# A graph kernel on one core: source numbers as 16-bit values in PSUM, and by-product tiles every sixth and seventh turn

## The chip, the cores and the metric

The kernel runs on one core of one Trainium2 chip. The metric is the device time of one execution, in microseconds (us). Engines are named as in the profile: PE is TensorE (PEld its weight loads), DVE VectorE, ACT ScalarE, POOL GpSimd, SP SyncE.

## What is computed

A graph of 3125 nodes with 64 features and 103125 edges (sorted by target node) passes four layers; each is added to its input and normalised. The third layer is the one that the change works on:

```python
for l in range(3):
    m = relu(concatenate([x[src], edge_attr]) @ msg_W[l] + msg_b[l])
    aggr = segment_sum(m, dst, n) * inv_cnt
    x = l2norm(relu(concatenate([aggr, x]) @ agg_W[l] + agg_b[l]))
    if l < 2:
        edge_attr = relu(concatenate([x[src], x[dst], edge_attr]) @ edge_W[l] + edge_b[l])
```

`x[src]` is a gather of one row for each of 103125 edges. The other layers are an attention layer, and two propagations over the adjacency counts.

## The kernel before, in words

The edges are cut into T = 202 tiles of 512 (128 partitions x J = 4). The nodes are NB = 25 blocks of 128. `setup_phase` turns the indices into numbers on chip: `G.src_f` holds each edge's source number as f32, `G.node_number` the number of each node, one column for each of the 25 blocks. After setup come the attention layer, a propagation, the three edge stages, and a last propagation.

**The three edge stages** are calls of `edge_phase` with the tags A, B and C. A has no edge update (L = 0) and also turns the adjacency counts (`counts`); B and C update the edge features of the layer before (L = 1). In each stage five engines run the same software pipeline, written by `pipeline`: in turn t an engine runs its list of steps, each for tile t minus the step's lag, in the order of the list. Turns come in rounds of R; a `Fori` loop has one round as its body, with prologue and tail written out. R is also the number of buffers of the rings (`rows`, `index`, `featT` and so on). R is 7 in A and 8 in B and C.

**Two ways to x[src].** For most tiles POOL fetches the rows: `gather` issues J = 4 indirect DMAs (L1410), each for 128 edges, after `index_ok` (ACT copied the indices, L1533) and after the message of the tile R places before is done (`msg_pre`). The last tile of each round goes *by product*: no gather, but 25 one-hot matrices times the node rows in bf16.
- `spread_sources` (PE, L1669) writes the 512 source numbers to all partitions of `ps_src`, by four f32 products with the identity.
- `compare` in A and `compare_mixed` in B and C (DVE, L1450 and L1472) make a one-hot for each of the 25 blocks, 128x512 bf16, by comparing `ps_src` with `G.node_number`. `cuts` spreads the 25 over the turns of a round: 3 or 4 a turn in A, 5 in each of five turns (`BUSY`) in B and C.
- `pick` and `pick_mixed` (PE, L1691 and L1713) multiply each one-hot with the node rows, four products a block, into `ps_g`.
- `collect` and `collect_mixed` (DVE, L1457 and L1481) sum the three parts. In B and C the picked rows are then turned on PE (`turn_picked`, L1721), copied by ACT (`evacuate_picked`, L1540) and enter the update as one more product (L1633).

The other steps of a tile: `turn` (PE: transposes into `ps_t`), `evacuate` (ACT, L1547 and L1552), `update` (PE, L1628 and L1629), `add_sources` (DVE, L1437, waits for the gathered rows in B and C), `relu_new`, `turn_new` (PE, L1643), `evacuate_new` (ACT, L1568), `messages` (PE, L1652), `add_message` (DVE, L1495, waits for the gathered rows in A), `scatter` (PE, L1664), `add` (DVE, L1503). `build` (DVE, L496 and L1425) prepares the target one-hots. In A `widen_counts` (ACT, L1581), `turn_counts` (PE, L1730) and `keep_counts` (ACT, L1589) turn four blocks of counts a turn, in the first 25 rounds.

On PE in stage A the order in a turn is `turn`, `messages`, `scatter`, `turn_counts`, `pick`, `sources`. On DVE the compares are the last steps of a turn. The two lines that say what goes by product, and how many are skipped by POOL:

```python
by_product = lambda q: (parts is not None and q == R - 1) or (mixed is not None and q == TURNS - 1)
    def gather(t, q, i):
        if by_product(q):
            return
```

## Time and profile before

| what | value |
|---|---|
| median of 3 runs | 4477.39 us (4476.77 to 4479.55) |
| the profiled execution, own time | 4476.62 us |
| its span in the trace | 4474.9 us |
| PE, DVE, POOL busy | 82%, 75%, 63% of the span |
| granted TensorE clock, mean | 0.924 |

The page divides the span into 40 slices:

```profile
PE   2888888888596777777778888889878888888877
DVE  5788888888755777777757777778757777877665
ACT  0555555555222444444423333333333333333320
POOL 0777777777102777777746777777737777777600
PEclk9899999999697999999978999999969999999979
```

A slice is 112 us. Attention fills slices 2 to 10, stage A 13 to 20, stage B 22 to 29, stage C 30 to 37; between and behind them lie the projections and the propagations. A digit is the busy share in tenths; the gaps between POOL's gathers are not in its row.

### The profile page before, as it was taken

The page shows a single profiled execution, that of the slowest core. Times are in us where ns is not written, and L with a number is a line of the kernel's source. Part 1 is how long each engine was busy: PE and PEld are TensorE (multiplying, and loading weights), DVE is VectorE, ACT ScalarE, POOL GpSimd, SP SyncE. Part 2 cuts the span into 40 slices and gives each one's busy share as a digit, 9 for nine tenths or more (in the row PEclk, how much of TensorE's full clock was granted, in tenths as well). Part 3 has the DMA queues.
Part 4 walks back from the last instruction along what each step waited for, and adds up shares of the span by engine and source line. Part 5 has one row for each costly group of instructions (what it writes and reads, how often), then busy time and mean ns, then how long its engine had stood idle before and what let it go on. Part 6 is the DMA issues. An engine that isn't in the chain of part 4 may idle for free. (4 is left out here: it accounts for less than half of the span.)

```text
span 4474.9 us, 117290 instructions
## 1 busy us (share of the span) xinstructions
PE 3659.0 (82%) x33211; PEld 3218.9 (72%) x33211; DVE 3346.2 (75%) x9922; ACT 1730.9 (39%) x5922; POOL 2824.9 (63%) x2950
## 2 busy tenths in 40 slices
PE   2888888888596777777778888889878888888877
PEld 1677777777495666666657888888868888888777
DVE  5788888888755777777757777778757777877665
ACT  0555555555222444444423333333333333333320
POOL 0777777777102777777746777777737777777600
PEclk9899999999697999999978999999969999999979
DMA  1222222222001333333325444444433333333200
GB/s 28 36 35 34 35 34 34 34 34 33 13 2 33 99 99 100 100 97 100 100 68 134 126 127 125 128 126 126 124 94 88 85 85 86 87 85 85 67 1 9
DMA packets 397531, 328.62 MB, mean 73 GB/s; under 512 B 189041, under 2 KB 347048, under 8 KB 397370
## 3 DMA queue, kind: packets, MB, share of 16 engines
q0 software_dynamic: 93440, 143.92, 15.1%
q1 hardware_dynamic: 301322, 182.28, 14.3%
q8 instruction: 77, 1.26, 0.1%
q10 hardware_dynamic: 2608, 0.46, 0.1%
q14 instruction: 84, 0.69, 0.1%
HBM read 251.63 MB, written 74.75 MB: 73 GB/s over the span
## 5 line engine op out<-in xcount | busy, mean ns | idle before, releaser
L586 POOL DMA_INDIRECT s_rows<-table,s_index x808 | 780.3, 966 | 246.9 <-issue 220.9
L1087 PE MATMUL ps_p<-parts,adj 128*128 128x192 bf16 (+1 forms) x3750 | 335.3, 250 | 65.5 <-DVE parts L1165 62.8
L1087 PEld LDWEIGHTS ps_p<-parts,adj 128*128 128x128 fp8e4 x3750 | 322.2, 118 | 78.6 <-issue 41.0
L707 ACT ACTIVATE s_away<-iota_p,src_neg 128x128 f16<-128x128 f16 x808 | 255.3, 386 | 0.0
L769 PE MATMUL ps_counts<-s_ohkey,s_ohsrc 128*128 128x500 f16 x808 | 217.1, 393 | 41.5 <-issue 41.0
L615 DVE TENSOR_SCALAR s_ohkey<-iota_key,s_key 128x500 f16<-128x500 f16 x808 | 242.8, 361 | 0.0
L751 PE MATMUL ps_turned<-iota_key,iota_p 128*128 128x256 f16 x1212 | 179.4, 288 | 38.2 <-PEq L134 38.2
L636 DVE TENSOR_TENSOR adj<-adj,ps_counts 128x500 f32 x202 | 134.2, 664 | 52.1 <-issue 51.1
L751 PEld LDWEIGHTS ps_turned<-iota_key,iota_p 128*128 128x128 f16 x1212 | 125.0, 103 | 55.6 <-issue 38.3
L727 ACT ACTIVATE s_mdiag<-stack_id,s_mcol 80x20 f32<-80x20 f32 x202 | 62.5, 310 | 207.8 <-DVE s_mcol L642 207.8
L1410 POOL DMA_INDIRECT e_rows0C<-table_c,e_index0C x104 | 99.6, 958 | 67.4 <-ACT e_index3C L1533 36.0
L769 PEld LDWEIGHTS ps_counts<-s_ohkey,s_ohsrc 128*128 128x128 f16 x808 | 73.1, 107 | 95.4 <-issue 53.2
L1410 POOL DMA_INDIRECT e_rows0B<-src_table,e_index0B x104 | 99.4, 956 | 65.8 <-ACT e_index3B L1533 34.4
L810 PEld LDWEIGHTS ps_sums<-s_oh,s_msg 128*69 128x69 f32 x1616 | 135.9, 151 | 1.5 <-DVE acc L682 0.6
L1410 POOL DMA_INDIRECT e_rows0A<-src_table,e_index0A x116 | 109.5, 944 | 43.4 <-issue 32.9
L642 DVE TENSOR_REDUCE s_mcol<-ps_masked 80x1 f32<-80x512 f32 x202 | 136.0, 673 | 0.6 <-PE ps_masked L787 0.4
L810 PE MATMUL ps_sums<-s_oh,s_msg 128*69 128x20 f32 x1616 | 133.7, 219 | 0.5 <-DVE acc L682 0.5
L712 ACT ACTIVATE s_ohsrc<-s_away 128x512 f16<-128x512 f16 x202 | 127.2, 630 | 17.0
L1410 POOL DMA_INDIRECT e_rows4A<-src_table,e_index4A x116 | 109.6, 945 | 37.5 <-issue 36.0
L1410 POOL DMA_INDIRECT e_rows3A<-src_table,e_index3A x116 | 109.9, 947 | 35.4 <-issue 30.2
L1410 POOL DMA_INDIRECT e_rows5A<-src_table,e_index5A x116 | 109.8, 946 | 35.4 <-issue 33.8
L1410 POOL DMA_INDIRECT e_rows2A<-src_table,e_index2A x116 | 109.5, 944 | 35.5 <-issue 33.7
(999 smaller groups left out, 13525.2 us busy)
## 6 DMA issues: line engine op xcount, KB each, us to landing
s_rows<-table,s_index POOLq DMA_INDIRECT x808
adj<-turned_counts SPq DMA_DIRECT2D x25, 400.0 KB
s_ea<-in_edge_attr_dram SPq DMA_DIRECT2D x201, 32.0 KB
e_ea0A<-in_edge_attr_dram SPq DMA_DIRECT2D x29, 128.0 KB
e_ea1A<-in_edge_attr_dram SPq DMA_DIRECT2D x29, 128.0 KB
e_ea2A<-in_edge_attr_dram SPq DMA_DIRECT2D x29, 128.0 KB
e_ea3A<-in_edge_attr_dram SPq DMA_DIRECT2D x29, 128.0 KB
e_ea4A<-in_edge_attr_dram SPq DMA_DIRECT2D x29, 128.0 KB
```

Of the source, the lines that this page charges most:

```text
L586: pool.indirect_dma_start(rows[q][:, j, :], None, table0, bass.IndirectOffsetOnAxis(ap=index[q][:, j:j + 1], axis=0)).then_inc(rows_in[q], 16)
L615: ins = dve.tensor_scalar(ohkey[q][j][:, :], G.iota_key[:, :], key[:, bass.ds(t, 1), j], None, ALU.is_equal)
L636: dve.tensor_tensor(window, window, ps_a[:, 0:S.NB * W], ALU.add).then_inc(adj_ok, 1)
L642: dve.reduce_max(mcol[q][:, :], ps_m[0:H * W, :], axis=AX.X).then_inc(mcol_ok, 1)
L707: ins = act.activation(away[q][:, j, :], G.iota_p[:, :], ACT.Abs, bias=G.src_neg[:, bass.ds(t, 1), j])
L712: act.activation(ohsrc[q][:, :, :], away[q][:, :, :], ACT.Relu, bias=1.0, scale=-1.0).then_inc(src_ok, 1)
L727: act.activation(mdiag[q][:, :], G.stack_id[0:H * W, :], ACT.Identity, scale=mcol[q][:, 0:1]).then_inc(mdiag_ok, 1)
L751: pe.matmul(out, G.iota_p[:, :], G.iota_key[:, 0:columns], start=True, stop=True)
L769: ins = pe.matmul(ps_a[:, 0:S.NB * W], ohsrc[q][:, j, :], ohkey[q][j][:, :], start=(j == 0), stop=(j == J - 1))
L810: ins = pe.matmul(ps_w[0:C0 + 1, 0:W], msg[q][:, j, :], oh[q][:, j, :], start=(j == 0), stop=(j == J - 1))
L1087: ins = pe.matmul(ps[n % NPS][:, 0:n_cols], weights[:, b, m * P:(m + 1) * P], parts[(k - 1) % 2][:, b, 0:n_cols], start=(b == 0), stop=(b ...
L1410: pool.indirect_dma_start(rows[q][:, j, :], None, table, bass.IndirectOffsetOnAxis(ap=index[q][:, j:j + 1], axis=0)).then_inc(rows_in[q], 16)
```

## The change

- `ps_src` becomes f16 (one bank), `src_now` f16; `spread_sources` uses four f16 transposes with a new identity `ident_h`. Source and node numbers are shifted by half of the node count (1600), so that they are whole numbers within plus and minus 2048. Setup makes `src_h` and `ident_h` by two more DVE instructions.
- R is 6 in stage A and 7 in B and C: every sixth and every seventh tile goes by product.
- `turn_counts` handles up to 5 blocks a turn in place of 4 (`PERC`), in 25 rounds of 6.
- In A PE's order in a turn becomes `turn`, `pick`, `scatter`, `messages`, `turn_counts`, `sources`. In B and C ACT's `evacuate_picked` moves from the front of its turn behind the other steps.
- `pipeline` leaves the loop at round `stop` and enters a second loop (`S.late`) behind it, where the tail was written out before.

```diff
+        self.half = self.NP // 2
...
+def pipeline(eng, n, stages, ring=4, windows=None, stop=None, S=None):
...
+    lead = 1 + -(-max(lag for lag, _ in stages) // ring)
+    lead = max(lead, 2)
...
-    last = stop or (n - 1) // ring
-    for t in range(2 * ring):
+    def rounds(first, last):
+        with eng.Fori(first, last) as i:
+            for q0 in range(ring):
+                turn(i, q0)
+    last = (n - 1) // ring
+    for t in range(lead * ring):
...
-    with eng.Fori(2, last) as i:
-        for q0 in range(ring):
-            turn(i, q0)
+    if stop:
+        rounds(lead, stop)
+        for t in range(ring * stop, ring * min(stop + lead, last)):
+            turn(t // ring, t % ring)
+        if stop + lead < last:
+            S.late = True
+            rounds(stop + lead, last)
+            S.late = False
...
+        rounds(lead, last)
...
-                pool.iota(G.node_number[:, :], [[P, S.NB]], base=0, channel_multiplier=1, allow_small_or_imprecise_dtypes=True).then_inc(iotas, 1)
+                pool.iota(G.node_number[:, :], [[P, S.NB]], base=-S.half, channel_multiplier=1, allow_small_or_imprecise_dtypes=True).then_inc(iotas, 1)
...
+                link(dve.tensor_scalar(G.src_h[:, 0:S.T, :], src_f[:, :, :], -float(S.half), None, ALU.add))
...
+                link(dve.tensor_copy(G.ident_h[:, :], G.ident[:, :]))
...
-        R = 7 if counts else 8 if mixed else 6
+        R = 6 if counts else 7 if mixed else 6
...
-            ps_src, ps_g = pb("ps_src"), [pb(f"ps_g{k}") for k in (0, 1)]
-            src_now = sb("e_src_now", [P, J], F32)
+            ps_src = ctx.enter_context(nc.psum_tensor("ps_src" + tag, [P, 1024], F16))
...
+            src_now = sb("e_src_now", [P, J], F16)
...
-            LAST, BUSY = TURNS - 1, 5
+            LAST, BUSY = TURNS - 1, min(TURNS - 2, 5)
...
-            ps_src, ps_g = pb("ps_src"), [pb(f"ps_g{k}") for k in (0, 1)]
-            src_now = sb("e_src_now", [P, J], F32)
+            ps_src = ctx.enter_context(nc.psum_tensor("ps_src" + tag, [P, 1024], F16))
...
+            src_now = sb("e_src_now", [P, J], F16)
...
+            PERC = -(-S.NB // R)
...
+            wide = three(lambda q: sb(f"e_wide{q}", [P, PERC, P], BF16))
+            turned_u8 = ring(lambda q: sb(f"e_turned{q}", [P, PERC * P], mybir.dt.uint8))
+            ps_c = ctx.enter_context(nc.psum_tensor("ps_c" + tag, [P, -(-PERC // 4) * 512], F32))
...
-            group = lambda q: (4 * q, min(4 * q + 4, S.NB))
-            unturned = lambda t: not (isinstance(t, int) and t >= S.NB * R)
+            group = lambda q: (S.NB * q // R, S.NB * (q + 1) // R)
+            unturned = lambda t: not (S.late or isinstance(t, int) and t >= S.NB * R)
...
-            assert S.NB * S.NP % CHUNKS == 0
+            CHUNK = -(-S.NB * S.NP // CHUNKS)
...
-                        n = S.NB * S.NP // CHUNKS
...
+                        n = S.NB * S.NP - CHUNK * i if isinstance(i, int) and i == CHUNKS - 1 else CHUNK
+                        sp.dma_start(reload[1][:, bass.ds(i * CHUNK, n)], reload[0][:, bass.ds(i * CHUNK, n)]).then_inc(reloaded, 16)
...
-                        ins = dve.tensor_scalar(hot[b][:, :, :].rearrange("p j e -> p (j e)"), ps_src[:, :], G.node_number[:, b:b + 1], None, ALU.is_equal)
+                        ins = dve.tensor_scalar(hot[b][:, :, :].rearrange("p j e -> p (j e)"), ps_src[:, 0:CH], G.node_number[:, b:b + 1], None, ALU.is_equal)
...
-                        ins = dve.tensor_scalar(place[b][:, :, :].rearrange("p j e -> p (j e)"), ps_src[:, :], G.node_number[:, b:b + 1], None, ALU.is_equal)
+                        ins = dve.tensor_scalar(place[b][:, :, :].rearrange("p j e -> p (j e)"), ps_src[:, 0:CH], G.node_number[:, b:b + 1], None, ALU.is_equal)
...
-                            act.copy(src_now[:, :], G.src_f[:, bass.ds(t + R, 1), :].rearrange("p o j -> p (o j)")).then_inc(src_taken, 1)
+                            act.copy(src_now[:, :], G.src_h[:, bass.ds(t + R, 1), :].rearrange("p o j -> p (o j)")).then_inc(src_taken, 1)
...
-                pipeline(act, S.T, ([(2, evacuate_picked)] if mixed else []) + [(0, take_index)] + halves(stages + [(message_at, relu_message)], lead) +
...
+                         ([(2, evacuate_picked)] if mixed else []) + ([(4, widen_counts), (6, keep_counts)] if counts else []), TURNS, stop=stop, S=S)
...
-                        ins = pe.matmul(ps_src[:, j * P:(j + 1) * P], src_now[:, j:j + 1].broadcast_to([P, P]), G.ident[:, :], start=True, stop=True)
+                        ins = pe.transpose(ps_src[:, j * P:(j + 1) * P], src_now[:, j:j + 1].broadcast_to([P, P]), G.ident_h[:, :])
...
-                         ([(1, pick), (0, sources)] if parts is not None else []) +
-                         ([(1, pick_mixed), (0, sources_mixed), (0, turn_picked)] if mixed else []), TURNS, stop=stop)
+                ordered = halves(stages + [(messages_at, messages), (scatter_at, scatter)])
...
+                    ordered = [(turn_at // 2, turn), (1, pick), (scatter_at // 2, scatter), (messages_at // 2, messages)]
+                pipeline(pe, S.T, ordered + ([(3, turn_counts)] if counts else []) + ([(0, sources)] if parts is not None else []) +
+                         ([(1, pick_mixed), (0, sources_mixed), (0, turn_picked)] if mixed else []), TURNS, stop=stop, S=S)
...
+        G.ident_h = sb("ident_h", [P, P], F16)
...
-            G.src_f, G.node_number = esb("src_f", [P, S.T + 8, J], F32), esb("node_number", [P, S.NB], F32)
+            G.src_f, G.node_number = esb("src_f", [P, S.T, J], F32), esb("node_number", [P, S.NB], F32)
+            G.src_h = esb("src_h", [P, S.T + 8, J], F16)
```

**POOL in stage A**, the rows of one written-out round and the next one's start (`e_rowsK` is buffer K of the ring, x4 the four gathers of a tile). Before:

```order
L1410 DMA e_rows0A<-src_table,e_index0A 128x64 x4
L1410 DMA e_rows1A<-src_table,e_index1A 128x64 x4
L1410 DMA e_rows2A<-src_table,e_index2A 128x64 x4
L1410 DMA e_rows3A<-src_table,e_index3A 128x64 x4
L1410 DMA e_rows4A<-src_table,e_index4A 128x64 x4
L1410 DMA e_rows5A<-src_table,e_index5A 128x64 x4
```

With the change:

```order
L1427 DMA e_rows0A<-src_table,e_index0A 128x64 x4
L1427 DMA e_rows1A<-src_table,e_index1A 128x64 x4
L1427 DMA e_rows2A<-src_table,e_index2A 128x64 x4
L1427 DMA e_rows3A<-src_table,e_index3A 128x64 x4
L1427 DMA e_rows4A<-src_table,e_index4A 128x64 x4
```

A round of POOL was six tiles of gathers, with the seventh tile skipped; it is five, with the sixth skipped.

**PE in stage A**, one turn (`ps_t` transposes of the edge features, `ps_m` messages, `ps_w` scatter, `ps_c` counts, `ps_g` picks; of these one block of three and the last, or five, are shown). Before, then with the change:

```order
L1613 MATMUL ps_tA<-ident,e_ea2A 128x128
L1614 MATMUL ps_tA<-ident,e_ea2A 128x128
L1652 MATMUL ps_mA<-weights,e_featT_2A 128x128 x2
L1664 MATMUL ps_wA<-e_oh1A,e_msg1A 64x20 x4
L1730 MATMUL ps_cA<-ident_bf,e_wide0A 128x128 x4
L1691 MATMUL ps_g0A<-node_partsA,e_hot7A 128x192 x2
L1691 MATMUL ps_g1A<-node_partsA,e_hot7A 128x192 x2
L1691 MATMUL ps_g0A<-node_partsA,e_hot8A 128x192 x2
```

```order
L1630 MATMUL ps_tA<-ident,e_ea3A 128x128
L1631 MATMUL ps_tA<-ident,e_ea3A 128x128
L1708 MATMUL ps_g0A<-node_partsA,e_hot13A 128x192 x2
L1708 MATMUL ps_g1A<-node_partsA,e_hot13A 128x192 x2
L1708 MATMUL ps_g0A<-node_partsA,e_hot14A 128x192 x2
L1708 MATMUL ps_g1A<-node_partsA,e_hot14A 128x192 x2
L1708 MATMUL ps_g0A<-node_partsA,e_hot15A 128x192 x2
L1708 MATMUL ps_g1A<-node_partsA,e_hot15A 128x192 x2
L1708 MATMUL ps_g0A<-node_partsA,e_hot16A 128x192 x2
L1708 MATMUL ps_g1A<-node_partsA,e_hot16A 128x192 x2
L1681 MATMUL ps_wA<-e_oh2A,e_msg2A 64x20 x4
L1669 MATMUL ps_mA<-weights,e_featT_3A 128x128 x2
```

The picks stood behind messages, scatter and counts; they stand now between the transposes and the messages that need ACT's copy of those transposes.

## Rows read from the trace of the kernel before

**Rows 1.** The page: busy time of the engines over the whole span.
```profile
PE 3659.0 (82%) x33211; PEld 3218.9 (72%) x33211; DVE 3346.2 (75%) x9922; ACT 1730.9 (39%) x5922; POOL 2824.9 (63%) x2950
```

**Rows 2.** Stretches (attention, A, B, C): busy PE, PEld, DVE, ACT, POOL; PEclk, DMA, GB/s.
```profile
117.00:1150.00 1033.00, 912.99 (x7212) 728.07 (x7212) 894.83 (x3814) 592.93 (x2204) 774.32 (x804) 0.94 0.21 34
...
1425.00:2310.00 885.00, 650.53 (x6476) 558.07 (x6475) 636.42 (x1364) 399.57 (x979) 657.74 (x696) 0.96 0.38 97
...
2366.00:3277.00 911.00, 805.34 (x7602) 749.55 (x7601) 697.33 (x1686) 292.88 (x1056) 683.80 (x708) 0.95 0.45 125
...
3334.00:4245.00 911.00, 805.14 (x7604) 749.07 (x7603) 696.67 (x1687) 292.47 (x1056) 686.37 (x708) 0.95 0.32 85
```

**Rows 3.** Gathers of one buffer each: ns min/median/max, first to last start.
```profile
L1410 POOL DMA_INDIRECT e_rows0A<-src_table,e_index0A x116: 938/944/1022, 1425.3 to 2278.7; - x116
L1410 POOL DMA_INDIRECT e_rows5A<-src_table,e_index5A x116: 940/944/1063, 1450.3 to 2303.7; - x116
L1410 POOL DMA_INDIRECT e_rows1B<-src_table,e_index1B x104: 940/944/1105, 2370.9 to 3264.4; - x104
```

**Rows 4.** Timeline of POOL in A: start, us, instruction, [idle before <-releaser].
```profile
1927.48 0.94 POOL L1410 DMA_INDIRECT e_rows4A<-src_table,e_index4A  x1 [0.31 <-DVE e_msg0A L1495]
1929.80 0.94 POOL L1410 DMA_INDIRECT e_rows4A<-src_table,e_index4A  x1 [1.38 <-issue]
```

**Rows 5.** DVE's waits for gathered rows in B: us, times, longest.
```profile
DVE e_new_2B L1437 <- DMA e_rows6B<-src_table,e_index6B: 53.8, 19, 4.3
DVE e_new_1B L1437 <- DMA e_rows5B<-src_table,e_index5B: 19.1, 12, 2.0
```

**Rows 6.** Waits of the same view in A, one of six groups (48.7 us together).
```profile
DVE e_msg2A L1495 <- DMA e_rows5A<-src_table,e_index5A: 11.9, 5, 4.9
```

**Rows 7.** Timeline of DVE in a busy turn of B.
```profile
2702.54 0.73 DVE L1472 TENSOR_SCALAR e_hot5B<-ps_srcB,node_number 128x512 bf16<-128x512 f32 x1
...
2706.64 0.41 DVE L1425 TENSOR_TENSOR e_winbd_4B<-e_win4B,blockmask 80x256 f32<-80x256 f32 x1
...
2707.06 0.73 DVE L1472 TENSOR_SCALAR e_hot0B<-ps_srcB,node_number 128x512 bf16<-128x512 f32 x1
2707.73 0.73 DVE L1472 TENSOR_SCALAR e_hot1B<-ps_srcB,node_number 128x512 bf16<-128x512 f32 x1
```

**Rows 8.** Timeline of PE in B: a busy turn, and the spreading.
```profile
2706.49 0.46 PE L1628 MATMUL ps_u0B<-e_winbd_3B,e_ohT3B 80*128 80x128 f32 x2 [0.40 <-DVE e_new_2B L1437]
...
2716.85 1.06 PE L1669 MATMUL ps_srcB<-ident,e_src_nowB 128*128 128x128 f32 x8
```

**Rows 9.** Timeline of PE in A, a turn.
```profile
1903.78 0.27 PE L1613 MATMUL ps_tA<-ident,e_ea3A 128*128 128x128 f32 x1
...
1904.72 0.71 PE L1652 MATMUL ps_mA<-weights,e_featT_3A 128*128 128x128 f32 x4 [0.56 <-ACT e_featT_3A L1552]
1905.37 0.64 PE L1664 MATMUL ps_wA<-e_oh2A,e_msg2A 128*64 128x20 f32 x8
1906.54 0.40 PE L1730 MATMUL ps_cA<-ident_bf,e_wide1A 128*128 128x128 bf16 x4 [0.53 <-ACT e_turned0A L1589]
1906.77 0.33 PE L1691 MATMUL ps_g0A<-node_partsA,e_hot11A 128*128 128x192 bf16 x2
...
1907.76 0.27 PE L1613 MATMUL ps_tA<-ident,e_ea4A 128*128 128x128 f32 x1
```

**Rows 10.** Attention: its gathers (page), and its f16 compares on the timeline.
```profile
L586 POOL DMA_INDIRECT s_rows<-table,s_index x808 | 780.3, 966 | 246.9 <-issue 220.9
...
700.89 1.12 DVE L615 TENSOR_SCALAR s_ohkey<-iota_key,s_key 128x500 f16<-128x500 f16 x4
```

**Rows 11.** Timeline of POOL in B, beside Rows 7.
```profile
2706.62 1.25 POOL L1410 DMA_INDIRECT e_rows4B<-src_table,e_index4B  x1 [0.30 <-issue]
```

**Rows 12.** Timeline of DVE, end of setup.
```profile
51.44 0.58 DVE L284 TENSOR_SCALAR src_neg<-src_r 128x808 f32<-128x808 f32 x1
52.05 0.23 DVE L286 CAST ident_bf<-ident 128x128 bf16<-128x128 f32 x1
```

More of the change, by code:

```diff
@@ L36, in __init__ @@
         self.NW = -(-n // W)
+        self.late = False
+        self.half = self.NP // 2
+        assert self.half <= 2048
         assert self.T == self.TF + 1 and self.TR > 0 and self.T <= 512 and W >= H
@@ L42, in later @@
     return not (isinstance(t, int) and t < ring)
-def pipeline(eng, n, stages, ring=4, windows=None, stop=None):
+def pipeline(eng, n, stages, ring=4, windows=None, stop=None, S=None):
+    lead = 1 + -(-max(lag for lag, _ in stages) // ring)
+    lead = max(lead, 2)
     def turn(i, q0):
@@ L1291, in edge_phase @@
             hot = [sb(f"e_hot{b}", [P, J, P], BF16) for b in range(S.NB)]
-            ps_src, ps_g = pb("ps_src"), [pb(f"ps_g{k}") for k in (0, 1)]
-            src_now = sb("e_src_now", [P, J], F32)
+            ps_src = ctx.enter_context(nc.psum_tensor("ps_src" + tag, [P, 1024], F16))
+            ps_g = [pb(f"ps_g{k}") for k in (0, 1)]
+            src_now = sb("e_src_now", [P, J], F16)
             src_taken, src_ready, hot_ok, picked, collected = (sem("e_" + n) for n in ("src_taken", "src_ready", "hot_ok", "picked", "collected"))
@@ L1302, in edge_phase @@
             hot = [sb(f"e_hot{b}", [P, J, P], BF16) for b in range(2 * PER)]
-            ps_src, ps_g = pb("ps_src"), [pb(f"ps_g{k}") for k in (0, 1)]
-            src_now = sb("e_src_now", [P, J], F32)
+            ps_src = ctx.enter_context(nc.psum_tensor("ps_src" + tag, [P, 1024], F16))
+            ps_g = [pb(f"ps_g{k}") for k in (0, 1)]
+            src_now = sb("e_src_now", [P, J], F16)
             picked_x, picked_xT = idle[:, 0:C].rearrange("p (j c) -> p j c", j=J), idle[:, C:2 * C]
@@ L1383, in load_counts @@
                     if q == 0 and not (isinstance(i, int) and i >= CHUNKS):
[L1384 to L1385 removed]
+                        n = S.NB * S.NP - CHUNK * i if isinstance(i, int) and i == CHUNKS - 1 else CHUNK
+                        sp.dma_start(reload[1][:, bass.ds(i * CHUNK, n)], reload[0][:, bass.ds(i * CHUNK, n)]).then_inc(reloaded, 16)
                 pipeline(sp, S.T, [(0, load)] + ([(R - 1 if L else 4, keep_features)] if keep is not None else []) +
[L1387 removed]
+                         ([(6, store_counts)] if counts else []) + ([(R, load_counts)] if reload else []), TURNS, stop=stop, S=S)
                 if reload:
@@ L1411, in gather @@
                             ap=index[q][:, j:j + 1], axis=0)).then_inc(rows_in[q], 16)
-                pipeline(pool, S.T, [(0, gather)], TURNS, stop=stop)
+                pipeline(pool, S.T, [(0, gather)], TURNS, stop=stop, S=S)
             @block.vector
@@ L1506, in _ @@
                          halves([(sources_at[k], add_sources(k)) for k in range(L)] + [(message_at, add_message), (1, build), (add_at, add)]) +
-                         ([(0, compare)] if parts is not None else []) + ([(0, compare_mixed), (0, collect_mixed)] if mixed else []), TURNS, windows, stop)
+                         ([(0, compare)] if parts is not None else []) + ([(0, compare_mixed), (0, collect_mixed)] if mixed else []), TURNS, windows, stop, S)
                 dve.wait_ge(added, S.T)
@@ L1517, in take_index @@
                     if (parts is not None or mixed) and isinstance(t, int) and t == 0:
-                        act.copy(src_now[:, :], G.src_f[:, LAST, :]).then_inc(src_taken, 1)
+                        act.copy(src_now[:, :], G.src_h[:, LAST, :]).then_inc(src_taken, 1)
                     if mixed and q == BUSY and not (isinstance(t, int) and t - q + LAST + TURNS >= S.T):
@@ L1521, in take_index @@
                         act.sem_inc(indexing, 1)
-                        act.copy(src_now[:, :], G.src_f[:, bass.ds(t + (LAST - BUSY + TURNS), 1), :].rearrange("p o j -> p (o j)")).then_inc(src_taken, 1)
+                        act.copy(src_now[:, :], G.src_h[:, bass.ds(t + (LAST - BUSY + TURNS), 1), :].rearrange("p o j -> p (o j)")).then_inc(src_taken, 1)
                     if by_product(q) and parts is not None:
@@ L1593, in _ @@
                     stages += [(sources_at[k], relu_new(k)), (turn_new_at[k], evacuate_new(k))]
-                pipeline(act, S.T, ([(2, evacuate_picked)] if mixed else []) + [(0, take_index)] + halves(stages + [(message_at, relu_message)], lead) +
-                         ([(4, widen_counts), (6, keep_counts)] if counts else []), TURNS, stop=stop)
+                pipeline(act, S.T, [(0, take_index)] + halves(stages + [(message_at, relu_message)], lead) +
+                         ([(2, evacuate_picked)] if mixed else []) + ([(4, widen_counts), (6, keep_counts)] if counts else []), TURNS, stop=stop, S=S)
             @block.tensor
@@ L1734, in _ @@
                     stages += [(update_at[k], update(k)), (turn_new_at[k], turn_new(k))]
-                pipeline(pe, S.T, halves(stages + [(messages_at, messages), (scatter_at, scatter)]) + ([(3, turn_counts)] if counts else []) +
-                         ([(1, pick), (0, sources)] if parts is not None else []) +
-                         ([(1, pick_mixed), (0, sources_mixed), (0, turn_picked)] if mixed else []), TURNS, stop=stop)
+                ordered = halves(stages + [(messages_at, messages), (scatter_at, scatter)])
+                if parts is not None:
+                    ordered = [(turn_at // 2, turn), (1, pick), (scatter_at // 2, scatter), (messages_at // 2, messages)]
+                pipeline(pe, S.T, ordered + ([(3, turn_counts)] if counts else []) + ([(0, sources)] if parts is not None else []) +
+                         ([(1, pick_mixed), (0, sources_mixed), (0, turn_picked)] if mixed else []), TURNS, stop=stop, S=S)
 def node_update_phase(nc, S, G, tag, w_sum, out):
```

10 lines of the change are left out of this document (3 added, 7 removed).

## The prediction

> **What bounds the kernel now.** First the shares of the engines over the span [rows 1]: PE 82%, DVE 75%, POOL 63%. Read alone, they would name PE. An average over stages with different limits says little, so the stretches come next [rows 2]: stage A holds 696 gathers in 885 us, B and C hold 708 each in 911 us. In none of the three is PE, DVE or ACT full: DVE is busy 636 of 885 us in A and 697 of 911 in B.
>
> Then the gathers themselves [rows 3]. In A the first starts at 1425.3 and the last, the 696th, at 2303.7: 695 steps of 1.264 us. In B the fifth starts at 2370.9 and the 708th at 3264.4: 703 steps of 1.271 us. One gather takes 0.944 us in the median, and between two lies a gap of 0.30 us in which POOL waits for no engine [rows 3, 4]. That is 1.25 us from start to start, so over the whole stage POOL runs within 2% of its own pace. The POOL share of 63% hides this because the gaps aren't counted. The other side of the same fact: DVE sits waiting for gathered rows, 53.8 + 19.1 = 72.9 us in B [rows 5] and 48.7 us in A [rows 6], with waits of up to 4.3 us at the last gathered tiles of a round. **The number of gathers times 1.25 us sets the three edge stages.** What the change must be asked is how many gathers it takes away, and whether the others can keep the new pace.
>
> **The gathers.** 202 tiles. In A every seventh tile goes by product: 28 tiles, 174 gathered, 174 x 4 = 696, which is the count of the rows. With every sixth it is 33, so 169 x 4 = 676: 20 fewer, 20 x 1.25 = 25.0 us. In B and C every eighth gives 25 products and 177 x 4 = 708; every seventh gives 28 and 174 x 4 = 696: 12 fewer, 15.0 us in each. By the mean steps (1.264, 1.271) it would be 25.3 and 15.3. The drain behind the last gather is the same chain of steps in either kernel; I cost it at nothing.
>
> **Can the others keep up in A?** POOL's new pace is 676 x 1.25 = 845 us for 202 turns, 4.18 us a turn. Before, without DVE's waits for rows, the turns took (885 - 48.7) / 202 = 4.14 us. That leaves nothing, and a turn now has 25/6 = 4.2 blocks to compare and pick in place of 3.6. Two edits pay for it.
> - The order on PE. A turn of PE took 1907.76 - 1903.78 = 3.98 us [rows 9]. In it are a wait of 0.56 us for ACT's copy of the transposes, one of 0.53 us for the counts, and 0.99 us of picks for three blocks, 0.33 each. The rest is 1.90 us. With 4.2 blocks it is 1.90 + 1.38 + 0.06 for the fifth block of counts = 3.34 us. The picks now stand where PE waited 0.56 us, and hide that wait (if they don't, 3.34 + 0.56 + 0.53 = 4.43 us, the upper end, which would be over POOL's pace). The wait for the counts hangs on ACT and may stay: 3.87 us, under 4.18.
> - The compare. From an f32 source in PSUM it takes 0.66 us from start to start (2707.06 to 2707.73) [rows 7]. No row has a 16-bit source in PSUM. The bounds are 0.66 (nothing gained) and the f16 compare in attention, SBUF to SBUF, four of 500 columns in 1.12 us, 0.28 each [rows 10]. I take 0.46, nearly the middle, as each row shares one property with it: the place of the source with one, the type with the other. DVE then spends 25 x 0.46 = 11.5 us of 25.0 us a round in A on compares, in place of 16.5. At any value within the bounds POOL stays the last to be ready as long as the order on PE pays, so this price is not a term of the sum.
>
> The Trainium skill has a rule on this price (VectorE: DVE Perf Modes, section "Why PSUM operands drop a tier"): an operand in PSUM caps an instruction at two elements a cycle, and at one for fp32. By that, 512 columns save 256 cycles of 0.96 GHz, and the compare would cost 0.66 - 0.27 = 0.39 us (an estimate from the page). No row here shows it; the sum is the same.
>
> **Can they in B and C?** POOL's round is now 24 x 1.27 = 30.5 us. The others' round of eight took (911 - 72.9) / 202 x 8 = 33.2 us. A busy turn of DVE took 4.52 us (2702.54 to 2707.06) [rows 7], so the three turns without compares took (33.2 - 5 x 4.52) / 3 = 3.5 us. In a busy turn PE waited 0.40 us for DVE [rows 8]; once DVE is done sooner, PE's 4.12 us set the turn. Seven turns: 5 x 4.12 + 2 x 3.5 = 27.6 us, and a little less since the spreading (1.06 us in eight pieces [rows 8]) becomes four 16-bit transposes. The margin to 30.5 is 2.9 us. Had the compares stayed as slow, 5 x 4.52 + 7.0 = 29.6 us would still fit. The shorter rings (7 buffers for 8, 6 for 7) cost nothing as long as POOL is behind the others: a gather needs the message of the tile R places back, and that is done four to five turns before. The same cover stands over ACT's moved copy and SP's chunks of the counts.
>
> **Setup** gets two instructions: one like the 0.58 us row over 808 columns and one like the 0.23 us row [rows 12], in DVE's chain: +0.8 us (0 if hidden).
>
> **Sum**, against the profiled execution's own 4476.6 us (0.8 us under the median of the runs, and 1.7 us over its span): 4476.6 - 25.0 - 15.0 - 15.0 + 0.8 = **4422 us**, 1.2% less.
>
> **Rivals.**
> 1. *More is gained.* In A POOL has a few pauses such as the one with 1.38 us of idle time inside one tile [rows 4]. They and the slow gathers make the difference of 1.264 to 1.25, 695 x 0.014 = 10 us. Should they go with less loaded engines: 4412 us. Against it: the rows name no engine as their cause.
> 2. *PE becomes the bound in B and C.* The mean granted clock is 0.95 of 2.4 GHz there [rows 2], with stretches near the 1.2 GHz level behind DVE's long waits. If the others' round came to 31.2 us (28.9 rounds in the 899 us that POOL needs now), B and C would gain nothing: 4452 us. From 27.6 us that takes a mean clock of 0.95 x 27.6 / 31.2 = 0.84. For it: a shorter round has the same stall more often. Against it: whoever is behind doesn't stall, so his clock has no reason to fall.
> 3. *The compare does not get faster and the order on PE doesn't pay.* A then needs 4.14 + 0.6 x 0.66 = 4.53 us a turn, 916 us, 31 more than now, and B and C still gain 30: 4476.6 + 31 - 30 + 0.8 = 4478 us, no change. That is also what an edit that changes the type but not the rate would give.
> 4. *The faster compare holds up the gathers: slower.* A gather of 1.25 us in place of 0.94 stands beside a DVE instruction with two operands in SBUF (2706.62 to 2707.87 on POOL, 2706.64 on DVE) [rows 7, 11]. In attention, where f16 compares run beside gathers, the mean gather is 0.966 us against 0.944 in the median [rows 3, 10], with compares running 0.28 of every 1.27 us (22%). With the change 33 x 25 + 2 x 28 x 25 = 2225 compares of 0.46 us run in 845 + 2 x 886 us, 39%. If the compares are the cause, each gather grows by 0.022 x 39 / 22 = 0.039 us, 2068 gathers, +81 us: 4503 us. It decides from 54 / 2068 = 0.026 us a gather. Against it: the 22 ns in attention have other candidates, and B, with no f16 compare, has slow gathers too. The Trainium skill (SBUF — State Buffer, section "Who interferes with whom") says which instructions contend with GpSimd: those in a two-port mode and those with two SBUF inputs. By its tier rule a PSUM source never gets the two-port mode, so the compare of this change would not contend, and 4422 would stand; the slow gather beside the two-operand instruction agrees with the first half.
>
> **How the numbers follow.** The forecast gets 0.75, rival 1 0.09, rival 2 0.08, rival 3 0.04, rival 4 0.04. A measurement of this kernel can tell 0.2%, 9 us, from no change. Faster: the first three, 0.92; same: rival 3, 0.04; slower: rival 4, 0.04. The range goes from 4410 (rival 1 with the mean steps) to 4450, nearly all of rival 2; it leaves out what lies beyond: 0.08 of rivals 3 and 4 and the ends of the first two.
>
> **What the new profile would show.** 676, 696 and 696 gathers, still 1.25 us apart, over about 860, 896 and 896 us of stage; DVE still waiting for rows in each; the compare between 0.3 and 0.66 us; PE in A without the 0.56 us wait ahead of the messages. I am wrong if POOL's steps lengthen (rival 4: the gathers themselves above 0.96 us; rivals 2 and 3: POOL waiting for `index` or `msg`, and DVE's waits for rows gone).

## The result, and the profile after

| what | before | with the change |
|---|---|---|
| median | 4477.39 us (4471.02 to 4479.69) | 4454.59 us (4452.6 to 4458.9) |
| ratio | | 0.9951, interval 0.9937 to 0.9966 |
| profiled execution, span | 4476.62, 4474.9 us | 4452.6, 4450.8 us |

The change gains 0.5%, where 1.2% was forecast; the range ended at 4450. First the stretches of the profile with the change (columns as in [rows 2]): attention, A, B, C.

```profile
117.00:1208.00 1091.00, 921.38 (x7164) 732.20 (x7165) 887.23 (x3791) 590.93 (x2196) 776.73 (x804) 0.91 0.20 33
1490.00:2339.00 849.00, 704.23 (x6885) 621.77 (x6885) 489.22 (x1498) 408.13 (x935) 638.40 (x676) 0.90 0.39 101
2396.00:3278.00 882.00, 809.33 (x7842) 754.53 (x7840) 570.22 (x1768) 285.30 (x1064) 660.65 (x696) 0.96 0.46 128
3335.00:4220.00 885.00, 816.68 (x7842) 761.75 (x7841) 570.05 (x1768) 284.69 (x1065) 663.76 (x696) 0.95 0.33 86
```

Each edge stage is shorter, and attention, which the diff doesn't touch, is longer. By the starts of POOL's gathers and DVE's last `add` of a stage:

| part | before | after | difference |
|---|---|---|---|
| first to last gather of attention | 1025.3 | 1083.4 | +58.1 |
| last gather of attention to first of A | 290.2 | 296.2 | +6.0 |
| A, first gather to last add | 883.6 | 848.6 | -35.0 |
| B | 909.7 | 880.8 | -28.9 |
| C | 909.1 | 883.9 | -25.2 |

With the 0.5 us by which setup grew these add up to -24.5 us; the spans differ by -24.1. The gathers of single buffers in A and B (columns as in [rows 3]): in A four buffers have 136 and the fifth 132, 676 in all. From the first to the last of `e_rows0A` are 663 steps of 1.249 us.

```profile
L1427 POOL DMA_INDIRECT e_rows0A<-src_table,e_index0A x136: 940/944/1012, 1489.8 to 2318.1; - x136
L1427 POOL DMA_INDIRECT e_rows4A<-src_table,e_index4A x132: 940/944/1042, 1509.8 to 2313.1; - x132
L1427 POOL DMA_INDIRECT e_rows5B<-src_table,e_index5B x116: 940/944/1058, 2421.7 to 3268.1; - x116
```

DVE waits for gathered rows in all three stages (three of the groups; 308 us together in A, 89 in B): POOL still sets them.

```profile
DVE e_msg1A L1512 <- DMA e_rows4A<-src_table,e_index4A: 96.7, 33, 4.1
DVE e_msg0A L1512 <- DMA e_rows3A<-src_table,e_index3A: 94.6, 32, 4.9
DVE e_new_2B L1454 <- DMA e_rows5B<-src_table,e_index5B: 67.7, 21, 4.8
```

The compare has its 16-bit source (timeline of DVE, B): 0.39 us from start to start, where [rows 7] showed 0.66.

```profile
2705.89 0.47 DVE L1489 TENSOR_SCALAR e_hot5B<-ps_srcB,node_number 128x512 bf16<-128x512 f16 x1
2706.29 0.47 DVE L1489 TENSOR_SCALAR e_hot6B<-ps_srcB,node_number 128x512 bf16<-128x512 f16 x1
```

**Attention.** One round of ten tiles is one passage of a loop. At its start DVE stands still. The timeline of DVE, then of PE, then of POOL:

```profile
426.78 0.16 DVE L696 TENSOR_TENSOR acc<-acc,ps_sums 69x20 f32 x1
434.92 0.68 DVE L650 TENSOR_TENSOR adj<-adj,ps_counts 128x500 f32 x1 [7.98 <-issue]
```
```profile
435.70 1.82 PE L783 MATMUL ps_counts<-s_ohkey,s_ohsrc 128*128 128x500 f16 x4 [7.44 <-issue]
```
```profile
432.78 0.94 POOL L600 DMA_INDIRECT s_rows<-table,s_index  x1 [0.30 <-issue]
439.19 1.27 POOL L600 DMA_INDIRECT s_rows<-table,s_index  x1 [5.47 <-DVE s_msg L688]
```

DVE waits for nothing that the profile shows. PE's products follow 0.1 us after DVE's add of the counts ends (434.92 + 0.68 = 435.60): its wait is called "issue" too, but it is DVE's. POOL was ahead of DVE, uses up its lead, and then loses 5.17 us. This happens 19 times. DVE's row in the view of waits, before and then with the change:

```profile
DVE adj L636 <- issue: 51.1, 19, 4.4
```
```profile
DVE adj L650 <- issue: 115.8, 19, 8.3
```

So the stall at the loop's start was there before too, 2.7 us on average, and POOL's lead covered most of it: POOL waited for `s_msg` for 20.7 us in all. Now the stall is 6.1 us on average, and POOL waits 79.3 us. The 58.6 us between the two match the 58.1 that attention lost. What else changed is the queue that brings instructions, between 300 and 1100 us (packets, MB, share), before and then with the change:

```profile
q14 instruction: 1, 0.01, 0.0%
```
```profile
q14 instruction: 73, 0.60, 0.3%
```

800 us hold 15 rounds, so about 5 packets of 8 KB a round where there was one in all. The code of attention is the same in both kernels on every engine; on DVE alone it begins two instructions later, behind the two that the change adds to setup.

### The profile page after: what moved, and what is told of

Same layout as the page of the kernel before. It is cut to its first block and busy times, and to the rows that moved or that the text cites. A ratio compares the mean times of both kernels' runs of the same rounds, so it can differ in the third digit from the quotient of the medians.

```text
span 4450.8 us, 119662 instructions
## 1 busy us (share of the span) xinstructions
PE 3740.8 (84%) x34099; PEld 3307.1 (74%) x34099; DVE 2944.9 (66%) x10221; ACT 1723.8 (39%) x5890; POOL 2761.9 (62%) x2906
## 3 DMA queue, kind: packets, MB, share of 16 engines
q8 instruction: 77, 1.26, 0.1%
## 5 line engine op out<-in xcount | busy, mean ns | idle before, releaser
L1427 POOL DMA_INDIRECT e_rows0C<-table_c,e_index0C x116 | 110.8, 955 | 70.7 <-ACT e_index3C L1550 35.7
L1427 POOL DMA_INDIRECT e_rows0A<-src_table,e_index0A x136 | 128.5, 945 | 42.0 <-issue 39.0
L1427 POOL DMA_INDIRECT e_rows2A<-src_table,e_index2A x136 | 128.6, 946 | 41.5 <-issue 41.5
L1427 POOL DMA_INDIRECT e_rows1A<-src_table,e_index1A x136 | 128.5, 945 | 41.5 <-issue 39.0
L1427 POOL DMA_INDIRECT e_rows3A<-src_table,e_index3A x136 | 128.3, 944 | 41.5 <-issue 37.8
L1427 POOL DMA_INDIRECT e_rows0B<-src_table,e_index0B x116 | 109.9, 947 | 69.5 <-ACT e_index3B L1550 34.4
L1427 POOL DMA_INDIRECT e_rows4A<-src_table,e_index4A x132 | 124.7, 945 | 40.2 <-issue 38.7
L801 PEld LDWEIGHTS ps_masked<-ident,s_masked 128*80 128x80 f32 x808 | 98.0, 126 | 48.3 <-issue 9.8
```

The lines of the kernel that those rows point to most:

```text
L801: ins = pe.transpose(ps_m[0:H * W, j * P:(j + 1) * P], masked[q][:, j, :, :].rearrange("p h w -> p (h w)"), G.ident[:, :])
L1427: pool.indirect_dma_start(rows[q][:, j, :], None, table, bass.IndirectOffsetOnAxis(ap=index[q][:, j:j + 1], axis=0)).then_inc(rows_in[q], 16)
```

## The experiments

Theory 1 for attention: the place of DVE's loop decides whether its code must be fetched again in each round. Rival: the two added conversions, or what they write, cost the time. Medians, with the ratio to the kernel before on the same chip.

**e1, the kernel before with two surplus instructions.**

```diff
                 link(dve.tensor_copy(G.ident_bf[:, :], G.ident[:, :]))
+                link(dve.tensor_copy(G.ident_bf[:, :], G.ident[:, :]))
+                link(dve.tensor_copy(G.ident_bf[:, :], G.ident[:, :]))
```

> The kernel before with two more DVE instructions at the end of setup: the copy of the identity to bf16 is made three times in place of once (two surplus copies, nothing else). Theory 1, place of the code: the two setup instructions of the change move DVE's later instructions by two places, and the loop of the attention stage is then fetched anew in each of its rounds. Then attention's 808 gathers take 1083 us from first to last start as in the changed kernel (1025 before), DVE shows one idle time of 2 to 5 us (issue) in each round of ten tiles, the instruction queue carries some 70 packets during attention (1 before), the edge stages stay at 884, 910 and 909 us, and the kernel takes about 4541 us. Theory 2, something else of the change slows attention (other SBUF addresses, the f16 tensors): attention 1025 us, the kernel 4478 us.

Measured: 4541.86 us, ratio 1.0156 (1.0133 to 1.018). Two copies of 0.23 us into a tile that already holds the same values cost 65 us: attention 1085.5 us, 74 packets, DVE's waits ahead of the counts 115.2 us. The stages stay near those of before (886.5, 907.3, 907.2).

**e2, the change with both conversions on POOL.**

```diff
-                link(dve.tensor_scalar(G.src_h[:, 0:S.T, :], src_f[:, :, :], -float(S.half), None, ALU.add))
-                link(dve.tensor_copy(G.ident_h[:, :], G.ident[:, :]))
+                pool.tensor_copy(G.ident_h[:, :], G.ident[:, :]).then_inc(iotas, 1)
+                pool.wait_ge(moved, TB * J)
+                pool.tensor_scalar(G.src_h[:, 0:S.T, :], src_f[:, :, :], -float(S.half), None, ALU.add).then_inc(iotas, 1)
+                pool.wait_ge(iotas, 6)
```

> The changed kernel with its two new setup instructions issued by POOL in place of DVE, at the end of POOL's part of setup. DVE's attention loop then stands where it stood before the change. Theory 1 (place of DVE's code): attention back to 1025 us and about 65 us less than the changed kernel, 4390 us; edge stages 849, 881, 884 us as in the changed kernel. Theory 2 (SBUF addresses or the tensors themselves): 4455 us as the changed kernel.

Measured: 4383.41 us, ratio 0.9799 (0.9777 to 0.982). Attention 1020.3 us, one packet, waits 51.1 us; stages 848.2, 881.4, 884.1. This version has all that the conversions write, and no stall; e1 had none of it, and the stall. So the rival falls, and theory 1 stands. What the change itself is worth is 2.0%, and the place of the code takes three quarters of it back (71 of 94 us).

**e9 to e11, e13 to e15, where the stall begins and ends.** Small copies of two columns, n of them, at the same place of the kernel before, run and profiled in one execution each. (The copies of e1 in the table are of 128 columns.)

```diff
+                for _ in range(n):
+                    link(dve.tensor_copy(G.ident_bf[:, 0:2], G.ident[:, 0:2]))
```

> One surplus two-column copy on DVE in the setup of the kernel before. Theory 1 (the place of DVE's code of the attention loop): no forecast for one place; either the attention gathers keep a step of 1.27 us (first to last start near 1025 us, one to three packets on the instruction queue between 300 and 1100 us) or they have the whole stall of the kernel with two surplus copies (1.345 us, 1085 us, some 74 packets), nothing between. Rival (the time that surplus work takes, or data in SBUF): no place dependence; attention within 2 us of 1025 us.

> Sixteen surplus two-column copies in the same place. Theory 1: with DVE's loop moved by sixteen instructions, either level again (1025 or 1085 us of attention, 1 or some 74 packets), not a sum of two stalls. Rival (each surplus instruction costs something of itself): eight times the 64 us of the two copies, or none.

> Sixty-four surplus two-column copies in the same place. Theory 1: if the instructions are brought in by blocks of a power of two, a shift by 64 brings the loop back to its old place within a block: attention 1025 us, about one packet; edge stages 884, 910, 909 us as in the kernel before, and the setup some 5 us longer. Rival (a loop that lies later is worse): the stall stays, 1085 us.

> 88 surplus two-column copies. DVE's attention loop is 344 instructions long, waits and register instructions counted. The Trainium skill (Runtime: NRT & Kernel Launch, Instruction fetch mechanics) gives two resident blocks of 256 instructions, so a loop of 344 touches a third block at 87 places out of 256. The first such place is at two surplus instructions (one: no stall, two: stall), so the last is at 88. Theory 1 with that rule: the stall is still there, attention 1075 to 1086 us, some 74 packets. Rival (a place decides, but with another size or length): either way.

> 89 surplus copies, one more. Theory 1 with the rule of two blocks of 256: the stall is gone at once, attention 1025 us, one packet, DVE's waits ahead of the counts back at 51 us. Rival (another size or length, or a loop that lies later is worse): as with 88.

> 256 surplus copies: the loop keeps its place within a block of 256. Theory 1 with the rule: no stall, attention 1025 us, one packet. Rival (a loop that lies later is worse, or more code in front costs something): stall, 1080 us. The setup is longer by 256 small copies, some 50 us by the 13 us that 64 of them took.

| instructions more | attention, us | packets, 300 to 1100 us | DVE's waits ahead of the counts, us | run, us |
|---|---|---|---|---|
| 0 | 1025.3 | 1 | 51.1 | 4476.6 |
| 1 | 1021.4 | 1 | 51.3 | 4468.2 |
| 2 (e1) | 1085.5 | 74 | 115.2 | 4539.4 |
| 16 | 1080.9 | 74 | 105.5 | 4547.4 |
| 64 | 1067.4 | 75 | 95.0 | 4533.1 |
| 88 | 1119.9 | 70 | 139.3 | 4601.5 |
| 89 | 1022.9 | 0 | 52.1 | 4499.5 |
| 256 | 1021.5 | 1 | 51.2 | 4527.5 |

The 88th and the 89th copy: one instruction more makes attention 97 us shorter. POOL's gathers there, with 88 and then with 89 (last start, idle time by releaser):

```profile
L588 POOL DMA_INDIRECT s_rows<-table,s_index x808: 940/944/2023, 127.2 to 1247.1; - x162
...
  DVE s_msg L676: 117.6, 96
```
```profile
L588 POOL DMA_INDIRECT s_rows<-table,s_index x808: 940/944/1867, 127.4 to 1150.3; - x162
...
  DVE s_msg L676: 21.3, 70
```

With 64 I had expected the stall to go, as for any block size of up to 64, and it stayed. DVE's loop is 344 instructions long (286 rows of its listing, and the waits and register instructions that it doesn't show). The stall is there at 2, 16, 64 and 88 instructions more, and absent at 0, 1, 89 and 256. The Trainium skill (Runtime: NRT & Kernel Launch, section "Instruction fetch mechanics") says that the instruction memory of most engines holds two blocks of 256 instructions, and that a taken branch to code outside them has to fetch first. By that (an estimate from the page) a loop of 344 touches a third block at 344 - 257 = 87 of 256 places; from the first at 2 these end at 88. The traces agree: the edge between 1 and 2 placed the window, and the other edge, between 88 and 89, and the 256 came out as said ahead of their runs. That the packets are DVE's is inferred: the profile doesn't say which engine a packet serves. Why DVE's waits vary between 95 and 139 us in the runs with the stall isn't settled.

**e16 and e18, one conversion on POOL, the other on DVE**, so that the loop moves by one instruction; **e17** is e2 again. The edits are the two halves of e2's.

> The change with ident_h alone made by POOL: DVE's loop stands one instruction later than before the change, not two. Theory 1: no stall; 4454.6 - 64.5 = 4390 us, between 4380 and 4395 (the version with both on POOL took 4383.4). Rival (it is src_h or the work itself that delays attention): 4420 to 4455 us.

> Both conversions on POOL, on the chip of this call. If the 10 ns by which each gather of the version with ident_h alone on POOL was slower belong to that run's chip or execution: 4383 us and gathers of 0.94 us here too. If chips differ for this change: 4400 to 4420, with before unchanged at 4475.

> src_h alone made by POOL, ident_h by DVE: DVE's loop again one instruction later. Theory (place of the loop): no stall, one packet between 300 and 1100 us, attention 1020 to 1030 us, 4380 to 4392 us. If any version with one of the two left on DVE has gathers of 0.95 us: 4410 to 4430.

e18, with `ident_h` still on DVE: 4384.97 us, ratio 0.9811 (0.979 to 0.9832), one packet, attention 1017.8 us. e17: 4384.71 us, ratio 0.9811 (0.9792 to 0.9831). e16, with `src_h` still on DVE: no stall either (one packet, waits 51.4 us), but 4417.41 us, ratio 0.9867 (0.9846 to 0.9887), 27 more than the 4390 expected. In its profiled execution, the slowest of its four (4429.51 us), every gather lasts about 0.955 us in place of 0.944; attention takes 1042.2 us and the stages 855.6, 890.6 and 896.6. In e17 and e18, on another chip, the gathers have their 0.944 us. e13 to e15 ran on e16's own chip, with 0.944 us too, so it isn't the chip alone; whether it is the kernel or that execution stays open.

**e3 and e4, which part shortens the stages.** e3 leaves the 16-bit numbers out, with both conversions, and keeps rounds and orders; e4 is e2 with rounds of 7 and 8, and with `src_f` given up after attention to make room.

```diff
-            ps_src = ctx.enter_context(nc.psum_tensor("ps_src" + tag, [P, 1024], F16))
+            ps_src = pb("ps_src")
...
-                        ins = pe.transpose(ps_src[:, j * P:(j + 1) * P], src_now[:, j:j + 1].broadcast_to([P, P]), G.ident_h[:, :])
+                        ins = pe.matmul(ps_src[:, j * P:(j + 1) * P], src_now[:, j:j + 1].broadcast_to([P, P]), G.ident[:, :], start=True, stop=True)
```
```diff
-        R = 6 if counts else 7 if mixed else 6
+        R = 7 if counts else 8 if mixed else 6
```

> The changed kernel without its 16-bit part: source numbers, spreading and compare in f32 as before, no f16 identity, setup as before; rounds of 6 and 7, the new order on PE and the other pipeline edits stay. Theory P (POOL alone sets the stages, at 1.25 us a gather): stages near 849, 881 and 884 us, 4390 us. Theory Q (the cheaper compare is what lets the others keep up): DVE has no waits for rows left in A, POOL waits for the message of the tile six places back, A takes 860 to 916 us, B and C 890 to 900; 4410 to 4480 us. By Theory Q POOL's slow gathers (63 of 708 in B before, 20 after) also stay near 60.

> The 16-bit part and the new orders alone: rounds of 7 and 8 as before, setup's two instructions on POOL, G.src_f freed after attention to make room. POOL has 696, 708 and 708 gathers again. If the changed kernel's steps (1.2495 us in A, 1.254 in B, 1.2585 in C, against 1.264, 1.271 and 1.274) come from the cheaper compare: stages 874, 897 and 900 us, 4447 us. If they come from the shorter rounds: stages 884, 910, 909 and 4478 us.

| | median, us | ratio | A | B | C |
|---|---|---|---|---|---|
| before | 4477.0 | | 883.6 | 909.7 | 909.1 |
| e4: 16-bit, order | 4440.73 | 0.9928 (0.9904 to 0.9952) | 873.0 | 902.8 | 898.6 |
| e3: rounds, order | 4418.92 | 0.9877 (0.9855 to 0.9899) | 849.0 | 901.1 | 902.5 |
| e2: all three | 4383.41 | 0.9799 (0.9777 to 0.982) | 848.2 | 881.4 | 884.1 |

In A the 16-bit compare is worth nothing (849.0 against 848.2). The pauses of [rows 4], 9.8 us in A beyond POOL's usual gap, are gone (0.1 us) in e3 and e4, which share PE's new order.

In B and C the 16-bit compare is worth 20 and 18 us. POOL hardly waits for the others in e3's B: 1.6 us in all beyond its gaps of 0.30 us. Its steps are 1.285 us because the gathers themselves last longer, together 23.4 us beyond 0.944 us each, against 4.3 us in e2. That is 19 of the 20 us. DVE doesn't wait for rows any more either (2.4 us in place of 92). POOL and the others are both at their limit there, and e3 doesn't tell what either would take without the other.

The long gathers are those of [rows 11]. Those that the timeline prints with more than 1.00 us, and their time beyond 0.944: 63 and 15.1 us in B before, 78 and 23.4 in e3, 31 and 4.5 in e4, 20 and 2.7 with the change. In all four runs every one of them starts within 0.3 us of the start of `build`'s product with `blockmask`, which has two operands in SBUF (L1425, as in [rows 7]). What such a meeting costs goes with the type of the compare. Where the product starts 0 to 0.1 us after the gather, the gather was long in 32 of 33 cases before (1.25 us on average) and in 57 of 58 in e3, but in none of 29 with the change (0.96 us) and none of 24 in e4. (With the shorter rounds of e7 and e8 the f16 versions have some again, 4 of 39 and 12 of 17.) One of the 29:

```profile
2509.51 0.95 POOL L1427 DMA_INDIRECT e_rows4B<-src_table,e_index4B  x1 [0.30 <-issue]
2509.56 0.41 DVE L1442 TENSOR_TENSOR e_winbd_5B<-e_win5B,blockmask 80x256 f32<-80x256 f32 x1
```

Against the number of compares as the cause: before and e4 have 625 each in B, e3 and the change 700 each. By which path the type acts isn't shown.

**e5 and e6, PE's order.** Both give PE its order of before in A, `turn`, `messages`, `scatter`, `turn_counts`, `pick`, `sources`: e5 in e2, e6 in e3.

```diff
-                if parts is not None:
-                    ordered = [(turn_at // 2, turn), (1, pick), (scatter_at // 2, scatter), (messages_at // 2, messages)]
-                pipeline(pe, S.T, ordered + ([(3, turn_counts)] if counts else []) + ([(0, sources)] if parts is not None else []) +
+                pipeline(pe, S.T, ordered + ([(3, turn_counts)] if counts else []) + ([(1, pick), (0, sources)] if parts is not None else []) +
```

> e2 with PE's order in stage A as before (turn, messages, scatter, counts, pick, sources): the order alone undone. By the forecast's sum, a turn of PE then takes 3.34 + 0.56 + 0.53 = 4.43 us and A 895 us, 46 more than 848 (4430 us in all). By the rows of e2, where DVE waits 313 us for rows in A (1.55 us a turn), there is room for a wait of 0.56 us: A stays at 848 and the kernel at 4384 us.

> e3 (all f32, new rounds) with PE's old order in stage A: the rounds alone are changed. The forecast's third rival gave 4.53 us a turn, A 916 us, the kernel about 4486 us. By the rows of e3, DVE waits 115 us for rows in A (0.57 us a turn), and the old order's 0.56 us would use that up: A 849 to 865 us, the kernel 4419 to 4435 us. B and C as in e3, 901 and 902 us.

e5: 4467.65 us, ratio 0.9992 (0.9982 to 1.0001), A 933.6. e6: 4529.46 us, ratio 1.0133 (1.0116 to 1.015), A 963.5. The order is worth 85 us of A (933.6 - 848.2); how much of it is the place of `pick`, and how much that of `scatter`, isn't told apart. In both I had expected less, since I had put the turn of PE at POOL's pace or a little over. One turn of PE in e5:

```profile
1604.54 0.71 PE L1671 MATMUL ps_mA<-weights,e_featT_2A 128*128 128x128 f32 x4 [0.56 <-ACT e_featT_2A L1571]
...
1606.45 0.40 PE L1749 MATMUL ps_cA<-ident_bf,e_wide0A 128*128 128x128 bf16 x4 [0.63 <-ACT e_turned5A L1608]
...
1609.41 0.71 PE L1671 MATMUL ps_mA<-weights,e_featT_3A 128*128 128x128 f32 x4 [0.70 <-ACT e_featT_3A L1571]
```

and one in e2, where none of its instructions waits:

```profile
1605.73 0.28 PE L1632 MATMUL ps_tA<-ident,e_ea2A 128*128 128x128 f32 x1
...
1607.70 0.64 PE L1683 MATMUL ps_wA<-e_oh1A,e_msg1A 128*64 128x20 f32 x8
1608.27 0.71 PE L1671 MATMUL ps_mA<-weights,e_featT_2A 128*128 128x128 f32 x4
1608.82 0.39 PE L1749 MATMUL ps_cA<-ident_bf,e_wide0A 128*128 128x128 bf16 x4
1609.05 0.28 PE L1632 MATMUL ps_tA<-ident,e_ea3A 128*128 128x128 f32 x1
```

4.87 us against 3.32, both with the picks of five blocks. On average a turn of e5's A took 933.6 / 202 = 4.62 us, over POOL's 4.18: PE is the bound there, and POOL waits 22 times at a round's first gather for ACT's `index`, 88.1 us together.

**e7, e8 and e12, shorter rounds still**, all with e2's setup (R in A / in B and C: 6/6, 5/6, 4/6).

> e2 with rounds of 6 in B and C too (A 6): 33 products in each, POOL 169 x 4 = 676 gathers, 20 fewer than e2. If POOL still sets them at 1.258 us a gather: B and C 25 us less each, 856 and 859 us, the kernel 4334 us. If PE is the bound (compares now fall on four turns of six, six or seven blocks a turn): e2 shows DVE waiting for rows 92 us in B and 77 in C, which is the room; the change adds 4.7 rounds of picks and compares, 4.7 x 8.3 = 39 us of PE, less what POOL gives up, 25 us; room is left, but 12 to 28 us only: B and C 856 to 880 us.

> e2 with rounds of 5 in A and 6 in B and C: in A 40 products, POOL 162 x 4 = 648 gathers, 28 fewer than e2, 35 us less if POOL sets the stage: A 813 us; room for it by e2's 313 us of DVE waiting for rows in A, against 6.7 more rounds of picks and spreading (8.5 us each, 57 us). B and C as in e7. The kernel 35 us under e7, about 4299 us.

> The two setup conversions on POOL, every fourth tile by product in A, every sixth in B and C. 51 products and 151 gathered tiles in A, 604 gathers: at 1.25 us 755 us. But the others have 25/4 = 6.25 blocks a turn in place of 5. With rounds of five DVE waited for rows for 176.9 us of 813.9 us in A, so 637 us of others' work (3.15 us a turn); 1.25 blocks more by 0.39 us of compare and 0.33 us of pick give at most 3.15 + 0.41 + 0.49 = 4.05 us, 818 us if DVE and PE add up, 3.64 us and 735 us if only one of them sets the turn. Theory: A between 755 and 818 us, about 785; B and C as with rounds of six (878, 876). Total 4310, between 4280 and 4345. Rival: POOL still sets A, 755 us, 4280 us.

| R | median, us | ratio | A (gathers) | B | C |
|---|---|---|---|---|---|
| 6/7 (e2) | 4383.41 | 0.9799 (0.9777 to 0.982) | 848.2 (676) | 881.4 | 884.1 |
| 6/6 (e7) | 4369.12 | 0.9776 (0.976 to 0.9793) | 848.0 (676) | 878.1 | 875.6 |
| 5/6 (e8) | 4337.91 | 0.9705 (0.9688 to 0.9721) | 813.9 (648) | 879.4 | 877.0 |
| 4/6 (e12) | 4319.06 | 0.9646 (0.963 to 0.9662) | 794.2 (608) | 879.1 | 877.0 |

In B and C rounds of 6 save 20 gathers, 25 us, and give 3 and 9. The others are the bound: DVE waits for rows for 3.3 us in e7's B, and POOL waits 19 us beyond its gaps. With POOL still the bound I had expected 4334 us for e7 and 4299 for e8; of the two branches for e7 the other came, 856 to 880 us for B and C. In A rounds of 5 still pay in full (28 gathers, 34 us of 35). With 4, expected at 785 us, POOL waits for messages (27 us beyond its gaps) and PE has little idle time left, as the stretch of A (columns as in [rows 2]) and a pause of POOL show:

```profile
1416.00:2212.00 796.00, 776.65 (x8657) 710.41 (x8657) 675.39 (x1958) 393.84 (x856) 574.35 (x609) 0.99 0.37 105
```
```profile
1524.81 0.94 POOL L1429 DMA_INDIRECT e_rows0A<-src_table,e_index0A  x1 [1.69 <-DVE e_msg0A L1514]
```

PE is busy 98% of it, at a granted clock of 0.99. In A with the change it was busy 83%, at a clock of 0.90. That PE, and not DVE with 85%, sets the pace of e12's A is argued from these shares, not shown. e12 is the fastest version tried, 3.5% under the kernel before.

## Why the prediction was right or wrong

- **What bounds the stages: right.** 676, 696 and 696 gathers at 1.25 to 1.26 us, and DVE waiting for rows in all three.
- **The gathers: the mechanism right, the terms mis-sized.** Forecast -25.0, -15.0, -15.0; measured -35.0, -28.9, -25.2. The gathers taken away are worth about what was said in A and C (e2 against e4: 24.8, 21.4 and 14.5 us for 20, 12 and 12; of B's 21.4, 5.6 lie behind the last gather). Beyond that the steps of those left fell from 1.264, 1.271 and 1.274 to 1.250, 1.254 and 1.259 us. Rival 1 had that for A, 10 us, where the pauses went; the forecast took the fall in B and C, where the long gathers are, as none.
- **Rival 4, slower gathers: wrong way.** They became shorter. By the rule of the Trainium skill cited there (SBUF — State Buffer, section "Who interferes with whom") a VectorE instruction with two inputs in SBUF contends with GpSimd, and a compare whose only tensor source is in PSUM doesn't. The trace agrees: every gather over 1.00 us in B starts within 0.3 us of such a two-operand instruction, and with 700 of the new compares there are 20 of them in place of 63. The fall itself doesn't follow from the rule, and its cause is open.
- **Can the others keep up in A: right, and decisive.** The new order carries it. The upper end without it, 4.43 us a turn, was measured as 4.62 (e5). With it a turn with five blocks took 3.32 us (e2), where 3.34 was forecast for 4.2 blocks, and the wait for the counts went as well as that for the transposes. That the compare's price is no term of the sum held for A alone.
- **"Had the compares stayed as slow, ... 29.6 us would still fit" in B and C: wrong.** From add to add, a turn of e3's B took 4.56 us with five compares and 3.98 without: 30.8 us for seven. The prediction had 4.52, read from a row, and 3.5, which no row showed: it was what an average round left over. POOL's own round came out at 24 x 1.285 = 30.8 us too, so nothing of the margin was left, and e3 gained 9 and 7 of 15 us.
- **The compare: 0.46 taken, 0.39 measured.** The 0.39 is the estimate from the Trainium skill's rule about operands in PSUM (VectorE: DVE Perf Modes, section "Why PSUM operands drop a tier"); the trace agrees with that rule.
- **Rivals 2 and 3 didn't occur.** e6, with none of what was meant to keep PE up, shows what rival 3 would have been: 963.5 us in A, not 916.
- **Setup: the step that failed.** "Setup gets two instructions ...: +0.8 us". Their own time is that (0.58 and 0.23 us), and 0.5 us of it shows at attention's start. But they move all of DVE's later code by two places, and attention then stalls at the start of each round. With setup's 0.5 us, A begins 64.5 us later. No rival had this; the prediction priced what the two instructions do and not what they shift. Without it the stages' larger gain would have made 4390 us, under the range as well. Two errors of opposite sign stood against each other: setup was put 63.7 us too low, and the stages' gain 34.1 too low. That the measured time lies only 5 us beyond the range is luck.

## What to carry to other kernels

An instruction added to one engine's setup moves all of its later code. Where a loop is longer than what stays resident, its place decides whether it is fetched again in every round: look, in both kernels, at the packets of the instruction queue in a steady stretch, and at "issue" waits at the loop's first instruction. If they differ in a stage that the diff doesn't touch, move the added instructions to an engine with a short loop, or shift the loop. A stage that is bound by one engine's steady pace is priced by that engine's mean step. Where the mean step is longer than the engine's own pace, ask what makes it longer, and whether the change takes that away.

## What the runs showed of the hardware that I had not expected

- One instruction more or less ahead of a loop of 344 makes attention's 1020 us longer or shorter by 64 (from one to two) or 97 us (from 88 to 89).
- Even with one packet on the instruction queue in 800 us, DVE stands still for 2.7 us on average, 4.4 at most, at the start of each of the loop's rounds (51.1 us in 19); POOL's lead hid most of it.
- In four traces (before, the change, e3, e4) the long gathers of B, over 1.00 us, all start within 0.3 us of the start of one VectorE instruction with two operands in SBUF. Where that one starts up to 0.1 us after the gather, the gather takes 1.25 us on average in the two with f32 compares and 0.96 in the two with f16. The path isn't shown.
- In the profiled execution of one version (e16) every gather took about 0.955 us, in all others 0.944 in the median; over its 2876 gathers 11 ns make 32 us. Its cause is open.
